# Score operands in another row order: every second and fourth partition instead of neighbours

## The chip, the cores and the metric

The kernel runs on one core of a Trainium2 chip. The metric is device time in microseconds (us): from the first to the last instruction on the device and what lies around it. Before the change the median of three runs is 993.75 us (993.37 to 994.98). The engines are called PE (TensorE, matrix products; PEld is its weight load), ACT (ScalarE), DVE (VectorE), POOL (GpSimd) and SP (SyncE, which issues nearly all DMAs here). SBUF is the on-chip memory of 128 partitions.

## The reference

One decoder layer over x of 8 batches x 512 tokens x 256 channels, in float32, with 16 heads of 16 channels:

```python
x = _layernorm(x + self_attention(x))         # scores q k^T / 4 + relative-position bias, softmax, out projection
x = _layernorm(x + cross_attention(x, ctx))   # scores x ctx^T / 16, softmax; keys and values are ctx itself
x = _layernorm(x + ffn(x))                    # each token goes to one of 8 experts, 256 -> 1024 -> 256
```

The relative-position bias takes one of 32 values per head by the distance of two tokens; from a distance of 91 on it is one constant for each side.

## The kernel before

**Stages.** The 16 attention passes run one after the other: batches 0 to 7 of the self-attention (n = 0 to 7 in the code) and then batches 0 to 7 of the cross attention (n = 8 to 15). After them come the experts, with other code, which the change doesn't touch. A pass has 16 blocks k = 4 g + c: g is a group of four heads, c one of four chunks of 128 keys. For each block PE makes four score products (L511, one for each head, 128 keys x 512 queries), in the self-attention DVE adds the near part of the bias (L874), ACT takes the exponential (L781), and PE weighs the values two blocks behind (L523). The passes are woven together: while batch b is in its blocks, PE also makes q, k and v of batch b + 1 and the output projection of batch b - 1.

**The score operands.** A float32 product is made of rounded parts: q and k are each split into a high and a low part, and the product is hi hi + hi lo + lo hi. The kernel makes this one matmul by stacking the parts along the contraction, that is along the partitions. `kst` (keys) and `qst` (queries) are [128, 8, 512]: an even head lies in partitions 0 to 63 and an odd one in 64 to 127, `SLOTS` = 8 heads in each half. Within a half, before the change:

- rows 0 to 31: `kst` holds k hi and k lo of 16 channels in turn, `qst` holds q hi twice;
- rows 32 to 47: `kst` holds k hi again, `qst` holds q lo;
- rows 48 to 55 (`FAR_ROW`, `FAR_ROWS` = 8): the constant far part of the bias, high and low for each of four key chunks: `kst` has ones where the chunk is, `qst` the bias values;
- row 56 (`SHIFT_ROW`): a constant that is taken off all self scores;
- rows 57 to 63: zeros, not read.

The self-attention multiplies 57 rows (`ROWS`), the cross attention, which has no bias, 48 (`FAR_ROW`).

**Loads.** q and k parts (in the cross attention: parts of x1 and of the context) are first stored to memory (`s_qk`, `s_x1_parts`, `s_ctx_parts`) and loaded back in the stacked form, since heads and channels change places on the way. `load_pair(n, pair)` loads the groups 2 pair and 2 pair + 1, four slots of each half. It issues eight DMAs from SP: for each half, for `kst` and `qst`, one of 32 rows (L320, 256 KB) and one of 16 rows (L321, 128 KB). A row is 8 KB, whole in memory and in SBUF. PE waits for pair 0 at block 0 and for pair 1 at block 8 (`scores`, L503 on). SP may issue the load of a pair when the scores of that pair of the pass before are done and the parts are stored.

**Order.** Each engine has its own program in a fixed order, and semaphores tie them together. SP's order is `load_first`, then `self_body(b)` and `cross_body(c)`: all DMAs of SP pass through one queue in this order, and an SP wait holds up all that stands behind it.

**A second program.** If the sums of the exponentials come out unsound, the whole attention runs again with maxima taken off (`exact`). With the given inputs it doesn't run. It alone calls `no_far_rows` (L379), which overwrites the far rows of `qst` with zeros, and `peek` (L699).

Of the kernel before, what the change touches and what calls it, by code (L numbers as in the profile page):

```python
# [9 lines left out]
F32 = mybir.dt.float32  # L10
# [5 lines left out]
B, N, C = 8, 512, 256  # L16
H, D = 16, 16
P = 128
# [3 lines left out]
PAIRS = G // 2  # L22
# [28 lines left out]

HALF = P // 2
SLOTS = H // 2
FAR_ROW = 3 * D
FAR_ROWS = 2 * NC
SHIFT_ROW = FAR_ROW + FAR_ROWS
ROWS = SHIFT_ROW + 1
SELF_SCALE = D ** -0.5


# [21 lines left out]
def spot(h):  # L82

    return HALF * (h % 2), h // 2


def rank_of(h):
# [22 lines left out]
def attention(nc, io, scratch, kst, qst, strip, split, raw0, w_hi0, w_lo0, plan, ident, minus_half, homes, early):  # L110
# [4 lines left out]
    def sem(name):  # L115
        sems.append(ctx.enter_context(nc.semaphore(name)))
        return sems[-1]

    with ctx:
        probs = sb("probs", [P, KEPT, 4, N])  # L120
        vals = sb("vals", [P, NC, H, 2 * D])
        rows, get_ids, par = early["rows"], early["get_ids"], early["par"]
# [79 lines left out]

        ld_tab, ld_far_in, ld_rows, ld_w, ld_wv, ld_x, ld_rest, ld_earlier = (sem(n) for n in (
            "ld_tab", "ld_far_in", "ld_rows", "ld_w", "ld_wv", "ld_x", "ld_rest", "ld_earlier"))
        rel_mm, rel_sb, st_rel, far_zero, far_hi, far_lo, st_far, ld_far, cleared, st_pad, ld_zeros = (sem(n) for n in (
            "rel_mm", "rel_sb", "st_rel", "far_zero", "far_hi", "far_lo", "st_far", "ld_far", "cleared", "st_pad", "ld_zeros"))
        kst_rows, qst_rows = sem("kst_rows"), sem("qst_rows")
        ld_strip = [sem("ld_strip0"), sem("ld_strip1")]
        qk_mm, qk_hi, qk_lo, v_mm, v_nat, v_ready = (sem(n) for n in (
            "qk_mm", "qk_hi", "qk_lo", "v_mm", "v_nat", "v_ready"))  # L210
        st_parts = [sem(f"st_parts{i}") for i in range(4)]
        ld_pair = [sem(f"ld_pair{i}") for i in range(PAIRS)]
        scored, biased, exped, summed, ot_read, on_ready = (sem(n) for n in (
            "scored", "biased", "exped", "summed", "ot_read", "on_ready"))
# [31 lines left out]
        UNITS = 4 * BLOCKS  # L246
# [48 lines left out]
        def sync_program(sp, exact):  # L295
# [7 lines left out]
            def load_pair(n, pair):  # L303

                wait(sp, scored, UNITS * (n - 1) + 32 * (pair + 1))
                if n < B:
                    for s in st_parts[2 * pair:2 * pair + 2]:
                        sp.wait_ge(s, 16 * (n + 1))
                    k_from, q_from = qkp[n % 2, 1], qkp[n % 2, 0]
                else:  # L310
                    sp.wait_ge(st_ctx, 32 * (n - B + 1))
                    sp.wait_ge(st_xp[pair], 16 * (n - B + 1))
                    k_from, q_from = scratch["ctx_parts"][n - B], scratch["x1_parts"][n - B]
                some = slice(SLOTS // 2 * pair, SLOTS // 2 * (pair + 1))
                for half in range(2):
                    for src, dst in ((k_from, kst), (q_from, qst)):
                        row, at = HALF * half, P * pair + HALF * half
                        each = src[:, at:at + HALF].rearrange("t (d s) n -> d t (s n)", d=D)
                        two = each if dst is kst else bass.AP(each.tensor, each[:, 0].offset, [each.ap[0], [0, 2], each.ap[2]])
                        sp.dma_start(dst[row:row + 2 * D, some, :].bitcast(F32), two).then_inc(ld_pair[pair], 16)  # L320
                        sp.dma_start(dst[row + 2 * D:row + 3 * D, some, :].bitcast(F32), each[:, 0 if dst is kst else 1]).then_inc(ld_pair[pair], 16)  # L321

            def store_ctx(b):
                sp.wait_ge(ctx_split, b + 1)
# [51 lines left out]
                    sp.wait_ge(minus_max, H * n + h + 1)  # L376
                    sp.dma_start(qst[at + SHIFT_ROW:at + SHIFT_ROW + 1, i, :].bitcast(F32), probs[0:1, 1, 0, :]).then_inc(ld_shift, 16)

            def no_far_rows():  # L379

                sp.wait_ge(scored, UNITS * B)
                for half in range(2):
                    row, zero = HALF * half + FAR_ROW, HALF * half + ROWS
                    sp.dma_start(qst[row:row + FAR_ROWS - 1].bitcast(F32), qst[zero:zero + FAR_ROWS - 1].bitcast(F32)).then_inc(ld_zeros, 16)
                    sp.dma_start(qst[row + FAR_ROWS - 1:row + FAR_ROWS].bitcast(F32), qst[zero:zero + 1].bitcast(F32)).then_inc(ld_zeros, 16)

            def self_body(b):
                if exact:
# [35 lines left out]
            def cross_body(c):  # L424
                n = B + c
                if exact:
                    if c == 0:
                        no_far_rows()
                    store_maxima(n)
                if c == 0:  # L430
                    store_x1_parts(B - 2, 1)
                    store_x1_parts(B - 2, 0)
                if c > 1:
                    store_x2(c - 2)
                if c < B - 1:
                    load_context(c + 1)
                load_x1(c)
                if c < B - 1:
                    load_pair(n + 1, 0)
                if c == 0:  # L440
                    store_x1(B - 1)
                if c < B - 1:
                    load_pair(n + 1, 1)
                else:
                    store_x2(c - 1)
                if c == 0:
                    store_x1_parts(B - 1, 1)
                    store_x1_parts(B - 1, 0)
                    sp.wait_ge(biased, UNITS * B)
                    for m in range(2):  # L450
                        sp.dma_start(raw0[:, m, :], io["w_all"][0, :, m]).then_inc(ld_w0, 16)

            def load_first():
                sp.dma_start(table, io["table"]).then_inc(ld_tab, 16)
                sp.dma_start(onehot, io["onehot"]).then_inc(ld_tab, 16)
                sp.dma_start(xT[:], io["xT"][0].rearrange("(c p) n -> p c n", p=P)).then_inc(ld_x, 16)
                weights = io["w_qkvT"].rearrange("(c p) n -> p c n", p=P)
                sp.dma_start(w_qkv[:, :, 0:2 * C], weights[:, :, 0:2 * C]).then_inc(ld_w, 16)
                sp.dma_start(w_qkv[:, :, 2 * C:3 * C], weights[:, :, 2 * C:3 * C]).then_inc(ld_wv, 16)
                sp.wait_ge(rel_sb, 1)  # L460
                sp.dma_start(scratch["rel"], rel_row).then_inc(st_rel, 16)
                far = scratch["far"]
                sp.wait_ge(far_hi, 2)
                sp.dma_start(far[:, 0].rearrange("c h n -> h c n"), far_hi_part).then_inc(st_far, 16)
                sp.wait_ge(far_lo, 2)
                sp.dma_start(far[:, 1].rearrange("c h n -> h c n"), far_lo_part).then_inc(st_far, 16)
                sp.wait_ge(st_rel, 16)
                load_strip(0)
                for i in range(2):
                    store_parts(0, i)  # L470
                sp.wait_ge(st_far, 32)
                sp.wait_ge(qst_rows, 1)
                for half in range(2):
                    row = HALF * half + FAR_ROW
                    sp.dma_start(qst[row:row + FAR_ROWS].bitcast(F32),
                                 far.rearrange("c s h n -> (c s) h n")[:, SLOTS * half:SLOTS * half + SLOTS]).then_inc(ld_far, 16)
                sp.wait_ge(kst_rows, 1)
                load_pair(0, 0)
                for i in range(2, 4):
                    store_parts(0, i)  # L480
                sp.wait_ge(v_mm, 2)
                sp.dma_start(xT[:], io["xT"][1].rearrange("(c p) n -> p c n", p=P)).then_inc(ld_xT, 16)
                load_strip(1)
                sp.wait_ge(kst_rows, 2)
                load_pair(0, 1)
                load_rest()
                sp.dma_start(earlier_f32, io["earlier"]).then_inc(ld_earlier, 16)
# [14 lines left out]
        def tensor_program(pe, exact):  # L502
            def scores(n, k):  # L503
                g, c = divmod(k, NC)
                rows = FAR_ROW if n >= B and not exact else ROWS
                if k in (0, BLOCKS // 2):
                    pe.wait_ge(ld_pair[g // 2], PAIR_LOADS * (n + 1))
                for j in range(4):
                    at, i = spot(4 * g + j)
                    wait(pe, exped, UNITS * n + 4 * k + j - 3)  # L510
                    nc.tensor.matmul(sc[j][:], kst[at:at + rows, i, P * c:P * c + P], qst[at:at + rows, i, :],  # L511
                                     start=True, stop=True).then_inc(scored, 1)
# [186 lines left out]
            def peek(n):  # L699
# [3 lines left out]
                for pair in range(PAIRS):  # L703
                    pe.wait_ge(ld_pair[pair], PAIR_LOADS * (n + 1))
                if n >= B:
                    pe.wait_ge(ld_zeros, 64)
                rows = SHIFT_ROW if n < B else FAR_ROW
                for h in range(H):
                    at, i = spot(h)
                    for c in range(NC):  # L710
# [1270 lines left out]
def shape_constants():  # L1981
# [3 lines left out]
    krows, qrows = np.zeros((2, P, N), np.float32)  # L1985
    for half in range(2):
        for chunk in range(NC):
            row = HALF * half + FAR_ROW + 2 * chunk
            krows[row:row + 2, P * chunk:P * chunk + P] = 1
        krows[HALF * half + SHIFT_ROW] = 1  # L1990
        qrows[HALF * half + SHIFT_ROW] = -SELF_SHIFT / SELF_SCALE
    number = np.tile(np.arange(E, dtype=np.float32), (P, 1))
# [45 lines left out]
```

## Time and profile before

| | |
|---|---|
| runs, median | 993.75 us (993.37 to 994.98) |
| profiled execution, first to last instruction | 990.2 us |
| PE busy | 910.2 us, 92% |
| ACT busy | 751.9 us, 76% |
| DVE busy | 697.2 us, 70% |
| POOL busy | 333.8 us, 34% |
| DMA moved | 174.19 MB, mean 176 GB/s |
| TensorE clock granted, mean | 0.957 of 2.4 GHz |

The profile is of one execution. It has instructions with start and duration, and for an idle stretch what ended it, by the semaphore that came last. A busy PE is one with a matmul in flight, also one that is held up. The last pass of the attention has its last block at about 688 us, and the experts take from some 737 us to the end.

### The profile page before, as it was taken

Reading aid. Unit: us, or ns where it says so; the run is one execution under the profiler, and the core shown is the slowest. Engines: PE = TensorE matmul, PEld = TensorE weight load, DVE = VectorE, ACT = ScalarE, POOL = GpSimd, SP = SyncE. Lnnn points to the kernel's source line nnn. Section 1 sums busy time; section 2 is a strip of 40 time slices with the busy share of each in tenths; the row PEclk is TensorE's granted clock in tenths of the full one; section 3 lists DMA queues with packets and bytes.
Section 4 is the critical chain, followed back from the end, with each engine's and each line's share of the span. In section 5 each row is a group of like instructions: output and inputs, shape, how many; then the busy total and the mean of one; then the engine's idle time right before and its main releaser. Section 6 shows DMA issues by size and latency. Waiting matters only on the chain. (4 is left out here: it accounts for less than half of the span.)

```text
span 990.2 us, 17054 instructions
## 1 busy us (share of the span) xinstructions
PE 910.2 (92%) x5535; PEld 506.6 (51%) x5535; DVE 697.2 (70%) x1821; ACT 751.9 (76%) x1417; POOL 333.8 (34%) x349
## 2 busy tenths in 40 slices
PE   5599999999999999999999999999328999999992
PEld 2133444444444433333343334333228999999992
DVE  5277877877887887546666766657706988888883
ACT  1378788887878787899999989998018888888781
POOL 4043222231304021001021222122434667566663
PEclk9599999999999999999999999999559999999997
DMA  8987779987786959789677877960246445364561
GB/s 223 217 215 184 193 177 267 253 203 219 204 203 181 223 165 186 153 140 259 135 137 158 165 139 124 174 146 23 84 135 234 157 152 222 138 229 169 181 234 37
DMA packets 76888, 174.19 MB, mean 176 GB/s; under 512 B 16881, under 2 KB 38055, under 8 KB 66728
## 3 DMA queue, kind: packets, MB, share of 16 engines
q1 hardware_dynamic: 69960, 158.18, 64.7%
q0 software_dynamic: 6496, 14.16, 4.1%
q8 instruction: 49, 0.80, 0.4%
q14 instruction: 63, 0.52, 0.2%
q10 hardware_dynamic: 320, 0.52, 0.1%
HBM read 124.05 MB, written 53.73 MB: 180 GB/s over the span
## 5 line engine op out<-in xcount | busy, mean ns | idle before, releaser
L781 ACT ACTIVATE probs<-sc 128x512 f32<-128x512 f32 x1024 | 530.4, 611 | 110.6 <-DVE sc L874 84.2
L511 PE MATMUL sc<-qst,kst 57*128 57x512 f32 (+1 forms) x1024 | 259.3, 470 | 12.2 <-DMA qst<-s_qk 10.2
L874 DVE TENSOR_TENSOR sc<-sc,strip 128x308 f32<-128x308 f32 (+1 forms) x512 | 192.3, 429 | 98.0 <-PE sc L511 96.5
L523 PE MATMUL ot<-probs,vals 128*32 128x512 f32 x1600 | 214.8, 609 | 0.1
L511 PEld LDWEIGHTS sc<-qst,kst 57*128 57x128 f32 (+1 forms) x1024 | 118.2, 186 | 163.3 <-ACT probs L781 117.8
L1767 ACT ACTIVATE f_h_hi<-f_h_ps,par 128x384 fp32r<-128x384 f32 x104 | 60.6, 583 | 42.0 <-PE f_h_ps L1678 37.8
L1803 DVE TENSOR_TENSOR f_h_lo<-f_h,f_h_hi 128x384 fp32r<-128x384 f32 x104 | 57.9, 556 | 25.3 <-ACT f_h L1768 25.2
L1911 POOL DMA_INDIRECT out<-f_normed,f_put_ids x39 | 56.0, 1435 | 54.0 <-DVE f_normed L1838 45.2
L880 DVE STREAM_TRANSPOSE turned<-ot 128x512 f32<-128x512 f32 x50 | 35.3, 707 | 48.6 <-PE ot L523 44.3
L1898 POOL DMA_INDIRECT home<-s_x,get_ids x45 | 54.1, 1203 | 38.8 <-DMA get_ids<-s_tokens 20.0
L1342 POOL TENSOR_SCALAR veps<-mv_self 128x4 f32<-128x4 f32 x8 | 1.9, 233 | 184.7 <-DVE mv_self L932 184.7
L523 PEld LDWEIGHTS ot<-probs,vals 128*32 128x32 f32 x1600 | 31.6, 108 | 55.8 <-issue 51.9
L1768 ACT ACTIVATE f_h<-f_h_ps,par 128x384 f32<-128x384 f32 x104 | 60.0, 577 | 0.0
L523 PE MATMUL ms<-probs,vals 128*32 128x512 f32 x448 | 59.5, 604 | 0.0
L1696 PE MATMUL f_y_ps<-w_hi,f_h_hi 128*128 128x256 f32 x168 | 47.3, 281 | 1.1 <-DVE f_h_lo L1803 1.1
L1696 PE MATMUL f_y_ps<-w_hi,f_h_lo 128*128 128x256 f32 x168 | 47.3, 281 | 0.0
L1696 PE MATMUL f_y_ps<-split,f_h_hi 128*128 128x256 f32 x168 | 47.2, 281 | 0.0
L1331 POOL COPY vals<-home 128x256 f32<-128x256 f32 x32 | 12.3, 400 | 95.6 <-PE ot L523 49.7
L1678 PE MATMUL f_h_ps<-f_xn_hi,w_hi 128*128 128x384 f32 x112 | 40.0, 357 | 3.7 <-DVE f_xn_lo L1790 2.0
L1696 PE MATMUL f_y_ps<-kst,f_h_lo 128*128 128x256 f32 x144 | 40.5, 281 | 0.0
L1696 PE MATMUL f_y_ps<-qst,f_h_hi 128*128 128x256 f32 x144 | 40.5, 281 | 0.0
L1696 PE MATMUL f_y_ps<-kst,f_h_hi 128*128 128x256 f32 x144 | 40.4, 281 | 0.0
(181 smaller groups left out, 1669.7 us busy)
## 6 DMA issues: line engine op xcount, KB each, us to landing
s_qk<-w_hi SPq DMA_DIRECT2D x32, 512.0 KB, 7.3
strip<-in_w_all SPq DMA_DIRECT2D x16, 1024.0 KB, 8.6
f_raw<-in_w_all SPq DMA_DIRECT2D x14, 1024.0 KB, 6.1
s_x<-x SPq DMA_DIRECT2D x8, 1026.0 KB, 11.8
kst<-s_qk SPq DMA_DIRECT2D x32, 256.0 KB, 6.2
qst<-s_qk SPq DMA_DIRECT2D x32, 256.0 KB, 7.4
s_x_parts<-split SPq DMA_DIRECT2D x16, 512.0 KB, 3.1
kst<-s_ctx_parts SPq DMA_DIRECT2D x32, 256.0 KB, 6.2
```

The source lines that it names most:

```text
L511: nc.tensor.matmul(sc[j][:], kst[at:at + rows, i, P * c:P * c + P], qst[at:at + rows, i, :], start=True, stop=True).then_inc(scored, 1)
L523: last = nc.tensor.matmul(sums_bank(n, g)[32 * j:32 * j + 32, :], vals[:, c, 4 * g + j, :], probs[:, k % KEPT, j, :], start=(c == 0), stop ...
L781: nc.scalar.activation(probs[:, k % KEPT, j, :], sc[j][:], ACT.Exp, scale=scale).then_inc(exped, 1)
L874: nc.vector.tensor_tensor(sc[j][:, lo:hi], sc[j][:, lo:hi], band_backwards(rank_of(4 * g + j), at, hi - lo), ALU.add).then_inc(biased, 1)
L880: nc.vector.transpose(turned[:].rearrange("p q f -> p (q f)"), sums_bank(n, g)[:]).then_inc(ot_read, 1)
L1678: last = nc.tensor.matmul(h_ps[f % H_BANKS][:], w[s][:, 0, F * d + P * f:F * d + P * f + P], x[s][:, d, :], start=(n == 0), stop=(n == len ...
L1696: last = nc.tensor.matmul(y_ps[t][:], x[at][:, some], w[s][:, 1, col], start=(f == 0 and n == 0), stop=(f == FC - 1 and n == 2))
L1767: nc.scalar.activation(h_hi[at][:], h_ps[f % H_BANKS][:], ACT.Relu, bias=bias).then_inc(h_hi_ready, 1)
L1768: nc.scalar.activation(h[at][:], h_ps[f % H_BANKS][:], ACT.Relu, bias=bias).then_inc(h_full, 1)
L1803: nc.vector.tensor_tensor(h_lo[at][:], h[at][:], h_hi[at][:].bitcast(F32), ALU.subtract).then_inc(h_ready, 1)
L1898: nc.gpsimd.indirect_dma_start(out=rows[s][:, t, :], out_offset=None, in_=rows_of, in_offset=bass.IndirectOffsetOnAxis(ap=get_ids[s][:, ST ...
L1911: nc.gpsimd.indirect_dma_start(out=out_rows, out_offset=bass.IndirectOffsetOnAxis(ap=put_ids[:, STEP * t:STEP * t + 1].bitcast(U32), axis= ...
```

## The change

Within a half the rows lie in another order. The 32 rows of the first load go to every second partition (0, 2, ... 62), the 16 rows of the second load to every fourth from 1 (1, 5, ... 61), the eight far rows to every fourth from 3 (3, 7, ... 31), then seven zero rows (35 to 59), and the shift row is 63. So the self scores now multiply 64 rows, and the cross scores 63 (all but the shift row). In these the far rows have to be zero in the cross attention, and so the first program too now overwrites them once: `no_far_rows` is called by `load_pair` for n = 8, ahead of the eight loads of each pair, and issues four SBUF-to-SBUF copies each time (two of 7 rows, two of 1 row, 8 KB a row). PE waits for these at blocks 0 and 8 of n = 8.

```diff
-FAR_ROW = 3 * D
 FAR_ROWS = 2 * NC
-SHIFT_ROW = FAR_ROW + FAR_ROWS
-ROWS = SHIFT_ROW + 1
+ROWS = HALF
+SHIFT_ROW = ROWS - 1
...
+def pair_rows(half):
+    return slice(HALF * half, HALF * half + HALF, 2)
+
+def third_rows(half):
+    return slice(HALF * half + 1, HALF * half + HALF, 4)
+
+def far_rows(half, start, stop):
+    return slice(HALF * half + 4 * start + 3, HALF * half + 4 * stop, 4)
...
+        ld_zeros = [sem(f"ld_zeros{i}") for i in range(PAIRS)]
...
                 some = slice(SLOTS // 2 * pair, SLOTS // 2 * (pair + 1))
+                if n == B:
+                    no_far_rows(pair, some)
                 for half in range(2):
                     for src, dst in ((k_from, kst), (q_from, qst)):
-                        row, at = HALF * half, P * pair + HALF * half
+                        at = P * pair + HALF * half
...
-                        sp.dma_start(dst[row:row + 2 * D, some, :].bitcast(F32), two).then_inc(ld_pair[pair], 16)
-                        sp.dma_start(dst[row + 2 * D:row + 3 * D, some, :].bitcast(F32), each[:, 0 if dst is kst else 1]).then_inc(ld_pair[pair], 16)
+                        sp.dma_start(dst[pair_rows(half), some, :].bitcast(F32), two).then_inc(ld_pair[pair], 16)
+                        sp.dma_start(dst[third_rows(half), some, :].bitcast(F32), each[:, 0 if dst is kst else 1]).then_inc(ld_pair[pair], 16)
...
-            def no_far_rows():
-
-                sp.wait_ge(scored, UNITS * B)
+            def no_far_rows(pair, some):
+
                 for half in range(2):
-                    row, zero = HALF * half + FAR_ROW, HALF * half + ROWS
-                    sp.dma_start(qst[row:row + FAR_ROWS - 1].bitcast(F32), qst[zero:zero + FAR_ROWS - 1].bitcast(F32)).then_inc(ld_zeros, 16)
-                    sp.dma_start(qst[row + FAR_ROWS - 1:row + FAR_ROWS].bitcast(F32), qst[zero:zero + 1].bitcast(F32)).then_inc(ld_zeros, 16)
+                    for to, start in (slice(0, FAR_ROWS - 1), FAR_ROWS), (slice(FAR_ROWS - 1, FAR_ROWS), FAR_ROWS):
+                        zeros = far_rows(half, start, start + to.stop - to.start)
+                        sp.dma_start(qst[far_rows(half, to.start, to.stop), some, :].bitcast(F32), qst[zeros, some, :].bitcast(F32)).then_inc(ld_zeros[pair], 16)
...
             def scores(n, k):
                 g, c = divmod(k, NC)
-                rows = FAR_ROW if n >= B and not exact else ROWS
+                rows = SHIFT_ROW if n >= B and not exact else ROWS
                 if k in (0, BLOCKS // 2):
                     pe.wait_ge(ld_pair[g // 2], PAIR_LOADS * (n + 1))
+                    if n == B:
+                        pe.wait_ge(ld_zeros[g // 2], 64)
...
         for chunk in range(NC):
-            row = HALF * half + FAR_ROW + 2 * chunk
-            krows[row:row + 2, P * chunk:P * chunk + P] = 1
+            krows[far_rows(half, 2 * chunk, 2 * chunk + 2), P * chunk:P * chunk + P] = 1
```

## Rows read from the trace of the kernel before

**Rows 1.** The page's head: busy us, share of the span, instructions.
```profile
span 990.2 us, 17054 instructions
PE 910.2 (92%) x5535; PEld 506.6 (51%) x5535; DVE 697.2 (70%) x1821; ACT 751.9 (76%) x1417; POOL 333.8 (34%) x349
```
**Rows 2.** Stretches: us, PE, PEld, DVE, ACT, POOL busy, PEclk, DMA share, GB/s.
```profile
312.60:359.00 46.40, 46.34 (x265) 20.26 (x264) 36.48 (x99) 37.37 (x74) 10.42 (x11) 1.00 0.78 193
...
476.80:512.30 35.50, 35.50 (x228) 13.69 (x227) 21.63 (x74) 32.71 (x66) 7.39 (x12) 1.00 0.74 150
```
**Rows 3.** What ended PE's and PEld's idle time before L511: us, times.
```profile
  DMA qst<-s_qk: 11.4, 4
```
**Rows 4.** Timeline, 19 to 37 us: start, duration, engine, line, operation.
```profile
19.25 0.67 SPq L320 DMA_DIRECT2D kst<-s_qk  x1
...
19.64 2.54 PE L577 MATMUL ms<-home,xT 128*128 128x256 f32 x11
...
23.62 0.58 SPq L321 DMA_DIRECT2D qst<-s_qk  x1
24.24 0.94 SPq L300 DMA_DIRECT2D s_qk<-w_hi  x2
...
32.40 1.22 PE L511 MATMUL sc<-qst,kst 57*128 57x512 f32 x4 [10.23 <-DMA qst<-s_qk]
...
36.20 2.08 PE L561 MATMUL ms<-xT,home 128*128 128x512 f32 x2 [2.58 <-DMA xT<-in_xT]
```
**Rows 5.** Timeline, weight loads at block 8 of batches 4 and 6.
```profile
242.92 0.29 PEld L511 LDWEIGHTS sc<-qst,kst 57*128 57x128 f32 x3 [0.42 <-DMA qst<-s_qk]
243.44 0.18 PEld L511 LDWEIGHTS sc<-qst,kst 57*128 57x128 f32 x1 [0.22 <-ACT probs L781]
...
335.63 0.31 PEld L511 LDWEIGHTS sc<-qst,kst 57*128 57x128 f32 x3 [0.33 <-DMA qst<-s_qk]
```
**Rows 6.** Slices of 1 us at the start; last columns PEclk, DMA share, GB/s.
```profile
21.00:22.00 1.00, 1.00 (x6) 0.69 (x4) 0.00 (x0) 0.08 (x1) 0.00 (x0) 1.00 0.88 213
...
23.00:24.00 1.00, 0.00 (x0) 0.00 (x0) 0.00 (x0) 0.00 (x0) 1.00 (x3) 1.00 0.64 115
24.00:25.00 1.00, 0.00 (x0) 0.00 (x0) 0.00 (x0) 0.00 (x0) 0.04 (x1) 0.74 1.42 221
25.00:26.00 1.00, 0.00 (x0) 0.00 (x0) 0.00 (x0) 0.00 (x0) 0.00 (x0) 0.50 0.67 82
...
31.00:32.00 1.00, 0.00 (x0) 0.00 (x0) 0.00 (x0) 0.00 (x0) 0.00 (x0) 0.50 1.02 383
```
**Rows 7.** DMAs into qst: issue on SP in ns, and landing.
```profile
L475 SPq DMA_DIRECT2D qst<-s_far x2: 412/412/412, 14.9 to 15.4; - x2
...
DMA to landing us min/median/max: 5.0/7.7/13.4
```
**Rows 8.** Batch 8: slice after pair 0, block 0, last load, block 8.
```profile
394.00:395.00 1.00, 1.00 (x4) 0.37 (x2) 0.70 (x3) 0.95 (x3) 1.00 (x1) 1.00 0.00 0
...
403.55 1.79 PE L511 MATMUL sc<-qst,kst 48*128 48x512 f32 x4
...
406.90 0.58 SPq L321 DMA_DIRECT2D qst<-s_x_parts  x1
...
424.13 0.73 PE L511 MATMUL sc<-qst,kst 48*128 48x512 f32 x4
```
**Rows 9.** Timeline, a self group of four score matmuls that nothing holds up.
```profile
364.12 0.73 PE L511 MATMUL sc<-qst,kst 57*128 57x512 f32 x4
```
**Rows 10.** A slice of 2 us: the clock returns.
```profile
44.00:46.00 2.00, 2.00 (x8) 0.80 (x6) 0.00 (x0) 0.78 (x2) 0.00 (x0) 0.76 1.11 160
```
**Rows 11.** Timeline of batch 7 around the second fall.
```profile
366.34 1.54 DVE L890 TENSOR_TENSOR normed<-turned,rden 128x256 f32<-128x256 f32 x1
...
369.47 2.46 PE L511 MATMUL sc<-qst,kst 57*128 57x512 f32 x4 [0.69 <-ACT probs L781]
...
375.74 0.87 PE L511 MATMUL sc<-qst,kst 57*128 57x512 f32 x4
```

More of the change, by code:

```diff
@@ L204, in attention @@
             "ld_tab", "ld_far_in", "ld_rows", "ld_w", "ld_wv", "ld_x", "ld_rest", "ld_earlier"))
-        rel_mm, rel_sb, st_rel, far_zero, far_hi, far_lo, st_far, ld_far, cleared, st_pad, ld_zeros = (sem(n) for n in (
-            "rel_mm", "rel_sb", "st_rel", "far_zero", "far_hi", "far_lo", "st_far", "ld_far", "cleared", "st_pad", "ld_zeros"))
+        rel_mm, rel_sb, st_rel, far_zero, far_hi, far_lo, st_far, ld_far, cleared, st_pad = (sem(n) for n in (
+            "rel_mm", "rel_sb", "st_rel", "far_zero", "far_hi", "far_lo", "st_far", "ld_far", "cleared", "st_pad"))
         kst_rows, qst_rows = sem("kst_rows"), sem("qst_rows")
@@ L426, in cross_body @@
                 if exact:
-                    if c == 0:
-                        no_far_rows()
                     store_maxima(n)
@@ L473, in load_first @@
                 for half in range(2):
-                    row = HALF * half + FAR_ROW
-                    sp.dma_start(qst[row:row + FAR_ROWS].bitcast(F32),
+                    sp.dma_start(qst[far_rows(half, 0, FAR_ROWS)].bitcast(F32),
                                  far.rearrange("c s h n -> (c s) h n")[:, SLOTS * half:SLOTS * half + SLOTS]).then_inc(ld_far, 16)
@@ L705, in peek @@
                 if n >= B:
-                    pe.wait_ge(ld_zeros, 64)
-                rows = SHIFT_ROW if n < B else FAR_ROW
+                    for pair in range(PAIRS):
+                        pe.wait_ge(ld_zeros[pair], 64)
+                rows = SHIFT_ROW
                 for h in range(H):
```

## The prediction

> **What bounds the kernel now.** I read the page's head first, then the costly groups, the waits of TensorE on its score operands, the timeline of the start, bandwidth in slices of 1 us, and last the two places where the second kind of load could be late. The page [rows 1] shows TensorE busy for 92% and ScalarE for 76%. In the self-attention half a batch takes 46.4 us and TensorE is busy for 46.3 of them; in the cross half it takes 35.5 us, TensorE is marked busy throughout, but its score matmuls wait in order for the exponentials, which fill 32.7 us of ScalarE [rows 2]. The loads of `kst` and `qst` are not a bound there: they run beside the matmuls of the blocks before. The reader should look for places where the loads do end a wait. There are few: 11.4 us in 4 places, of which one place has 10.2 us [rows 3]. That one is the start of the first batch [rows 4]. The eight loads of pair 0 are issued from 19.25 to 24.20 us, TensorE has finished its projections at 22.2 us, and the first score matmul begins at 32.40 us, after 10.23 us of idling, released by the last `qst` load. The other three places are block 8 of batches 4, 5 and 6, where the weight load for the scores waits 0.42, 0.42 and 0.33 us for pair 1 [rows 5], of which the first and the last stand there.
>
> **Why a load of pair 0 takes that long.** Each of the eight loads goes to one half of the partitions: four carry 256 KB to 32 partitions, four carry 128 KB to 16. Slices of 1 us [rows 6] show 213 to 221 GB/s in the best ones, and 82 to 115 GB/s in the ones between, with DMA engines marked busy for 64% or more. As soon as the load is done and a store of 128 partitions follows, the same engines move 383 GB/s. So the engines could do more; what limits is on the receiving side, and it halves again when the 16-row load is the one in flight. The load drains from about 20.6 to 31.4 us, 10.8 us. Four 32-row loads at 217 GB/s take 262/217 = 1.2 us each, 4.8 us; the four 16-row loads have the other 6.0 us, 1.5 us each (87 GB/s).
>
> **Change 1: other partitions in the load.** Sizes, numbers of rows and numbers of DMAs in a load stay. The 16-row load goes from 16 neighbours to every fourth partition of 64, the 32-row load from 32 neighbours to every second of 64. I take it that where the rows lie sets the rate, and that the 16-row load then runs at the rate of the 32-row one, 131/217 = 0.6 us. That saves 4 x (1.5 - 0.6) = 3.6 us by the remainder just worked out; by the slice rate of 115 GB/s (1.14 us) it saves 4 x 0.54 = 2.2 us. A cap comes from issuing: the last load is issued at 24.20 us, and no `qst` load landed in under 5.0 us [rows 7], so the matmul can't begin before 29.2 us, a saving of 3.2. Below, the bound is nothing saved. I take 2.5 us, near the lower working, because slices of 115 and 82 mix both kinds. The 32-row load I leave at 217: nothing shown here goes to every second partition.
>
> The Trainium skill's page "SBUF — State Buffer", section "Door 1: The DMA port swizzle", says that rows 0 to 63 reach the same 8 ports as rows 0 to 31, and rows 0 to 15 only 4, at about 27 GB/s a port. The slices of 213 to 221 GB/s for 32 rows [rows 6] agree with its 218. It speaks against any gain for the 32-row loads, though they are spread over twice the distance; for the 16-row ones it would give 128 KB over 4 ports against 8, an estimate of 4 x 0.6 = 2.4 us a load.
>
> What stands behind the loads in the same queue are the store of parts 2 and 3 (issued at 24.24 us), the load of x of batch 1 and the second strip load [rows 4]; they come earlier by as much. TensorE's next wait, 2.58 us for x at 36.20 us, therefore moves as a whole and gives nothing back. The next thing that could be late is pair 1 of batch 0, issued when those stores land; it also moves.
>
> **Change 2: pair 1, batches 4 to 6.** The load of pair 1 also shortens by about 2.5 us. The waits there add up to 0.42 + 0.42 + 0.33 = 1.17 us [rows 5], the most that can go. The next releaser is right behind: within the same block a later weight load waits 0.22 us for ScalarE. I take 0.5 us. All other loads land before they are wanted, and gain nothing.
>
> **Change 3: eight small copies.** Ahead of the loads of batch 8 (the first cross batch) SP now issues four copies for each pair, from zero rows to the eight rows that held the far bias. A load of eight rows took SP 0.41 us to issue [rows 7], a pair load 0.58 us [rows 4], so each pair's loads are issued 1.6 to 2.3 us later. Each copy is of 7 rows or 1, of 8 KB a row, and the load they delay drains 2.5 us faster. With pair 0 landed, the queue is empty from 394 us, and the pair is wanted at 403.55 us: 9.5 us of cover. The last load of pair 1 is issued at 406.90 us, landing at 415.2 us with the median of 7.7 us or at 420.9 with the longest of 13.4; it is wanted at 424.13 us [rows 7, 8]. The cover is 3.2 us at the worst. What is queued on SP behind pair 1 are the stores of the x1 parts and the loads of x1 and of pair 0 of batch 9, all wanted a batch later. Cost nothing; with no cover it would be 2.3 us. TensorE's two added waits at batch 8 are for copies that landed before the loads.
>
> **Change 4: more rows in the matmuls.** The self scores go from 57 to 64 rows and the cross scores from 48 to 63. Groups of four score matmuls that nothing holds up took 0.73 us with 57 rows [rows 9] and 0.73 us with 48 (the last of [rows 8]). So rows cost nothing between these two; beyond 57 I have no row, but 57 and 64 stay within one half. Between the bounds, 0.01 us either way for each of 256 groups would be 2.6 us either way; I take 0. In the cross half ScalarE would hide it.
>
> **Clock.** TensorE falls from 2.4 to 1.2 GHz after it runs dry at 22.2 us (0.74 in the slice from 24 us, then 0.50 [rows 6]), and it is back between 44 and 46 us (0.76) [rows 10]. If the return moves with the work, the 2.5 us pass through whole. If it stays where it is, TensorE does the last 2.5 us before it at half speed and loses 1.25 us. A second, short fall stands in batch 7: DVE's division of the sums takes 1.54 us, TensorE then waits 0.69 us for an exponential, and from block 4 to block 5 pass 6.3 us (369.47 to 375.74) [rows 11], against 46.4/16 = 2.9 in batch 6. So 3.4 us hang on it.
>
> **The sum.** Span 990.2 - 2.5 - 0.5 = 987.2 us. The median of the runs shown, 993.75 us, lies 3.55 us above the span; I keep that distance: 993.75 - 3.0 = 990.75, say 990.8 us.
>
> **Rivals.**
> 1. Place doesn't matter, number does: a 16-row load is slow since each DMA engine has one row of it. The slices fit this as well (half the rows, half the rate). Then the order of rows is worth nothing and the time is 993.7 us. Against it: both kinds run far under the 383 GB/s that the same engines reach into memory, so something beyond the engines limits. Chance 0.14.
> 2. The clock keeps half: 993.75 - 3.0 + 1.25 = 992.0 us. Chance 0.15.
> 3. The fall of batch 7 goes away as the work shifts against it: 990.75 - 3.4 = 987.4 us. For it: batch 6, with the same work on DVE, ran at full clock throughout [rows 2]. Against: the gap itself is tied to work, which only moves. Chance 0.12.
> 4. Slower: writes to strided partitions are slower than to neighbours. With a fifth more for each load (2.2 us), the start loses 2.2 and block 8 of batches 4, 5 and 6, which has no slack at all [rows 5], loses it each time: 993.75 + 4 x 2.2 = 1002.5 us. Any lengthening decides at once there, as those waits are already above zero. No row shows a strided write. Chance 0.07.
>
> The forecast itself has 0.52, with a range of its own of 989.5 to 991.8 (start 1.7 to 3.2, pair 1 0 to 1.1). The range for all goes down to the third rival and up to no change: 987.3 to 993.8 us. A change of 0.2% is 2.0 us, about what a measurement can tell from none. Faster by more than that (under 991.8): nearly all of the forecast, the third rival and under half of the second, 0.67. Within: the first, the rest of the second, 0.25. Slower: the fourth and a new clock fall, 0.08.
>
> **What would show it.** Right: slices of the start without the dips to 82 and 115 GB/s; the first score matmul at about 29.9 us; 1.2 us slices of the same 217 GB/s on the 32-row loads; no wait on `qst` at block 8; batch time in the cross half unchanged at 35.5 us; the fall of batch 7 still there. Wrong: the matmul still at 32.4 us (rival 1); landing times of `kst` and `qst` over 7 us and waits on them in each self batch (rival 4); the first matmul late in batch 8, or cross groups of four longer than 0.73 us.

## The result

The changed kernel takes 986.1 us (median of 5 runs, 984.68 to 988.44), the one before 994.98 us in the same runs. The ratio is 0.9907 with a 95% interval of 0.9881 to 0.9933. In a second set of runs it was 988.72 us against 996.82 us, ratio 0.9916 (0.9899 to 0.9932). So the change brings 8 to 9 us where 3 were forecast, and the time lies 1.2 us below the range.

The head of the page after:

```profile
span 983.3 us, 17063 instructions
PE 907.9 (92%) x5535; PEld 505.3 (51%) x5535; DVE 697.2 (71%) x1821; ACT 752.1 (76%) x1417; POOL 333.6 (34%) x349
```

Busy times are nearly those of before [rows 1]: TensorE's is 2.3 us less, at a mean granted clock of 0.962 instead of 0.957, the others differ by at most 0.2 us (PEld by 1.3). No engine got less work, and a score matmul still takes 493 ns in the median. In the timeline of the start (start, duration, engine and line) the first load and the last one of pair 0, the first score matmul and the wait behind it answer to [rows 4]:

```profile
18.81 0.62 SPq L337 DMA_DIRECT2D kst<-s_qk  x1
...
23.26 0.59 SPq L338 DMA_DIRECT2D qst<-s_qk  x1
...
28.76 1.22 PE L526 MATMUL sc<-qst,kst 64*128 64x512 f32 x4 [6.01 <-DMA qst<-s_qk]
...
32.39 2.08 PE L576 MATMUL ms<-xT,home 128*128 128x512 f32 x2 [2.41 <-DMA xT<-in_xT]
```

The matmul comes at 28.76 us instead of 32.40. The wait for x of batch 1 stays as it was (2.41 against 2.58 us) and has moved along. Slices of 1 us (last columns: clock, DMA share, GB/s), as in [rows 6]:

```profile
21.00:22.00 1.00, 1.00 (x7) 0.87 (x6) 0.00 (x0) 0.60 (x1) 0.00 (x0) 1.00 1.05 279
...
23.00:24.00 1.00, 0.00 (x0) 0.00 (x0) 0.00 (x0) 0.38 (x1) 0.46 (x2) 1.00 0.96 189
24.00:25.00 1.00, 0.00 (x0) 0.00 (x0) 0.00 (x0) 0.00 (x0) 0.62 (x2) 1.00 0.97 229
...
26.00:27.00 1.00, 0.00 (x0) 0.00 (x0) 0.00 (x0) 0.00 (x0) 0.00 (x0) 0.50 0.93 180
```

The dips to 82 and 115 GB/s are gone; from 21 to 28 us each slice has 180 to 279 GB/s. (A slice counts the packets that start in it.) In the trace's DMA packets the 192 rows of pair 0 are in flight for 7.7 us (20.21 to 27.87), before for 10.8 (20.68 to 31.47). Of the 32 pair loads of the program each took 7.3 to 9.0 us, before 8.9 to 13.9.

What ended PE's idle time before the scores, SP's issue of the copies in ns, and the landing of all `qst` DMAs in us, to [rows 3] and [rows 7]; then the weight load at block 8 of batch 4, to [rows 5]:

```profile
L401 SPq DMA_DIRECT2D qst<-qst x8: 521/672/845, 376.7 to 399.2; - x8
...
  DMA qst<-s_qk: 6.0, 1
...
DMA to landing us min/median/max: 4.0/5.4/7.4
...
237.83 0.31 PEld L526 LDWEIGHTS sc<-qst,kst 64*128 64x128 f32 x3 [0.33 <-issue]
```

Stretches of batch 6, of batch 7, of a cross batch, and the slice in which the clock is back, to [rows 2] and [rows 10]:

```profile
38.00:40.00 2.00, 2.00 (x13) 0.60 (x12) 1.62 (x4) 1.40 (x4) 0.00 (x0) 0.83 1.08 238
307.60:354.00 46.40, 46.34 (x265) 20.27 (x264) 36.52 (x99) 37.35 (x74) 10.43 (x11) 1.00 0.67 193
354.00:397.90 43.90, 42.39 (x218) 15.19 (x217) 35.80 (x96) 34.31 (x67) 8.58 (x9) 0.96 0.61 172
471.20:506.70 35.50, 35.50 (x229) 13.66 (x228) 21.63 (x74) 32.66 (x66) 7.38 (x12) 1.00 0.63 151
```

The reader should see what did not change: batch 6 takes 46.4 us and the cross batch 35.5, with the same engines equally busy. Only the DMA share sank (0.78 to 0.67, 0.74 to 0.63). The gain of the profile, 6.8 us of span, stands at the start (3.64 us up to the first score matmul), in batch 0 (47.41 us long against 48.94), in batch 7 (43.82 against 44.51), and 0.8 us behind the last score matmul.

### The profile page after: what moved, and what is told of

Its sections match the earlier page's. It is cut to its first block and busy times, and to the rows that moved or that the text cites. A ratio compares the mean times of both kernels' runs of the same rounds, so it can differ in the third digit from the quotient of the medians.

```text
span 983.3 us, 17063 instructions
## 1 busy us (share of the span) xinstructions
PE 907.9 (92%) x5535; PEld 505.3 (51%) x5535; DVE 697.2 (71%) x1821; ACT 752.1 (76%) x1417; POOL 333.6 (34%) x349
## 5 line engine op out<-in xcount | busy, mean ns | idle before, releaser
L526 PE MATMUL sc<-qst,kst 64*128 64x512 f32 (+1 forms) x1024 | 259.2, 468 | 7.9 <-DMA qst<-s_qk 6.0
L526 PEld LDWEIGHTS sc<-qst,kst 64*128 64x128 f32 (+1 forms) x1024 | 117.7, 185 | 158.8 <-ACT probs L797 119.4
L1927 POOL DMA_INDIRECT out<-f_normed,f_put_ids x39 | 55.9, 1434 | 53.9 <-DVE f_normed L1854 45.2
L896 DVE STREAM_TRANSPOSE turned<-ot 128x512 f32<-128x512 f32 x50 | 35.4, 708 | 49.4 <-PE ot L538 45.1
```

The source lines that it names most:

```text
L896: nc.vector.transpose(turned[:].rearrange("p q f -> p (q f)"), sums_bank(n, g)[:]).then_inc(ot_read, 1)
L1927: nc.gpsimd.indirect_dma_start(out=out_rows, out_offset=bass.IndirectOffsetOnAxis(ap=put_ids[:, STEP * t:STEP * t + 1].bitcast(U32), axis= ...
```

## The experiments

A word on what is compared: each kernel was timed beside the kernel before on the same chip, and has a trace of one execution.

**The changed kernel again.** 

> The changed kernel again, beside the kernels below. The profile after showed a span of 983.3 us, and the spans of its five runs went from 982.9 to 986.6. Both theories expect 985 to 988 us, first score matmul at 28.8 us, batch 0 in 47.4 us, and that the clock is back at about 38.7 us. If the parts that are not at the start (0.7 us in batch 7, 0.9 us after the attention) are scatter, they differ here.

Measured: 988.72 us, ratio 0.9916 (0.9899 to 0.9932); first score matmul at 28.99 us, batch 0 in 47.96 us, clock back at 38.3 us. Batch 7 took 44.91 us this time and the stretch behind the last score matmul 302.80 us (300.12 in the first profile). So those two are scatter of one execution, the start is not. The time is 0.7 us above the 985 to 988 expected.

**Everything but the order.**

```diff
 def pair_rows(half):
-    return slice(HALF * half, HALF * half + HALF, 2)
+    return slice(HALF * half, HALF * half + 2 * D)
 def third_rows(half):
-    return slice(HALF * half + 1, HALF * half + HALF, 4)
+    return slice(HALF * half + 2 * D, HALF * half + 3 * D)
 def far_rows(half, start, stop):
-    return slice(HALF * half + 4 * start + 3, HALF * half + 4 * stop, 4)
+    return slice(HALF * half + 3 * D + start, HALF * half + 3 * D + stop)
```

> The changed kernel with everything it brings (64 and 63 rows in the matmuls, eight copies ahead of batch 8, two more waits) but the rows in the old order: 32 neighbours, 16 neighbours, then the far rows, zeros and the shift row. Theory (the place of the rows sets the rate of the loads): the time of the kernel before, ratio 0.998 to 1.002, first score matmul at 32.4 us, drain of pair 0 10.8 us. Rival (the gain comes from something else in the change, such as the number of rows in the matmul or code): the time of the kernel after, ratio about 0.991.

Measured: 995.16 us, ratio 0.9967 (0.9945 to 0.9990). The start, from its timeline and its slices:

```profile
35.81 1.22 PE L526 MATMUL sc<-qst,kst 64*128 64x512 f32 x4 [12.89 <-DMA qst<-s_qk]
...
24.00:25.00 1.00, 0.00 (x0) 0.00 (x0) 0.00 (x0) 0.00 (x0) 0.79 (x3) 1.00 0.87 115
...
27.00:28.00 1.00, 0.00 (x0) 0.00 (x0) 0.00 (x0) 0.00 (x0) 0.00 (x0) 0.50 0.30 33
```

The slow slices are back, and with them the late start. The load drained in 13.3 us and the matmul came even later than the 32.4 us expected (the kernel before reaches 35.8 us too, in the table below). The time is a little under that of before (by 0.3%, its interval ends at 0.1%), which stays unexplained. The 64 and 63 rows and the copies are not where the gain comes from: what is left of the change is the order of the rows.

**Only the 16-row loads spread.** `pair_rows` as in the diff above, `third_rows` every second of the other 32 partitions (`slice(HALF * half + 2 * D, HALF * half + HALF, 2)`), far rows between them.

> The 32-row loads go to neighbours as before; only the 16-row loads are spread, over every second of the other 32 partitions. Theory (only the 16-row load was held back by where it lies; the 32-row load runs at 217 GB/s in either order): the time of the kernel after, ratio 0.989 to 0.993, slices of the start without dips under 180 GB/s, first score matmul at 28.8 us. Rival (spreading the 32-row load over 64 partitions brings a part): between, 989 to 992 us, first score matmul at 30 us or later.

Measured: 989.65 us, ratio 0.9933 (0.9918 to 0.9949), and

```profile
29.09 1.22 PE L526 MATMUL sc<-qst,kst 64*128 64x512 f32 x4 [6.37 <-DMA qst<-s_qk]
...
22.00:23.00 1.00, 0.72 (x4) 0.30 (x2) 0.00 (x0) 0.24 (x1) 0.00 (x0) 1.00 1.05 156
...
24.00:25.00 1.00, 0.00 (x0) 0.00 (x0) 0.00 (x0) 0.00 (x0) 0.60 (x2) 1.00 1.15 262
...
26.00:27.00 1.00, 0.00 (x0) 0.00 (x0) 0.00 (x0) 0.00 (x0) 0.00 (x0) 0.50 0.91 180
```

Its 32 pair loads take 7.2 to 8.9 us, as with the full change, and pair 0 7.8 us against 7.7. So the 16-row loads were what was slow, and spreading the 32-row loads adds nothing that the trace shows. The numbers don't all fall on the theory's side: one slice has 156 GB/s where none under 180 was expected, the ratio lies just over the expected 0.989 to 0.993, and 989.65 us is a time that the rival allowed. The rival's late matmul (30 us or later) didn't come. The interval of the ratio overlaps that of the changed kernel (0.9899 to 0.9932), so a small share of the 32-row loads in the time is not excluded.

**Both halves in one DMA.** The new order has the two halves at one step through all 128 partitions, so a load can cover both, and a pair takes four DMAs instead of eight:

```diff
-        PAIR_LOADS = 8 * 16
+        PAIR_LOADS = 4 * 16
...
-                for half in range(2):
-                    for src, dst in ((k_from, kst), (q_from, qst)):
...
-                        sp.dma_start(dst[pair_rows(half), some, :].bitcast(F32), two).then_inc(ld_pair[pair], 16)
+                for src, dst in ((k_from, kst), (q_from, qst)):
+                    each = src[:, P * pair:P * pair + P].rearrange("t (d s) n -> d t (s n)", d=2 * D)
...
+                    sp.dma_start(dst[0:P:2, some, :].bitcast(F32), two).then_inc(ld_pair[pair], 16)
+                    sp.dma_start(dst[1:P:4, some, :].bitcast(F32), each[:, 0 if dst is kst else 1]).then_inc(ld_pair[pair], 16)
```

> The new order makes the two halves one evenly stepped set of partitions, so each load of kst and qst is one DMA of 64 or 32 rows over both halves: four DMAs for a pair instead of eight, same bytes. Theory (the receiving side limits: a half takes 217 GB/s, and the halves are separate): the load drains at 350 to 400 GB/s, in 4.0 to 4.8 us instead of 7.7, the first score matmul comes at about 26 us, and the time is 2 to 3 us under the kernel after. Rival (217 GB/s is a limit of loads of 8 KB rows from memory, whatever the partitions): the drain stays at 7.7 us, and the time is that of the kernel after.

Measured: 987.77 us, ratio 0.9910 (0.9893 to 0.9926), that of the changed kernel.

```profile
28.76 1.22 PE L524 MATMUL sc<-qst,kst 64*128 64x512 f32 x4 [5.59 <-DMA qst<-s_qk]
...
22.00:23.00 1.00, 1.00 (x6) 0.69 (x4) 0.00 (x0) 0.07 (x1) 0.00 (x0) 1.00 0.73 295
23.00:24.00 1.00, 0.17 (x1) 0.00 (x0) 0.00 (x0) 0.60 (x1) 0.04 (x1) 1.00 0.99 410
...
25.00:26.00 1.00, 0.00 (x0) 0.00 (x0) 0.00 (x0) 0.00 (x0) 0.04 (x1) 1.00 0.59 164
```

A slice of 410 GB/s, all of it packets for `kst` and `qst`, shows that 217 GB/s is the limit of one half, not of the loads. But slices of 164 stand between, pair 0 still took 7.0 us where 4.0 to 4.8 were expected (later pairs 4.1 to 7.1), and its first load was issued only at 19.92 us, so the first matmul is no earlier. The theory had the limit right and the gain wrong. Why the rate doesn't hold, this run doesn't show.

**The two halves in turn.** The two `for` lines of the load are swapped.

> The changed kernel with its eight loads of a pair in another order: half 0 and half 1 in turn, instead of four loads of half 0 and then four of half 1. Theory A (each half takes 217 GB/s on its own, and the engines can have rows for both in flight): drain 5 to 6.5 us instead of 7.7, first score matmul 1 to 2 us earlier, 1 to 2 us under the changed kernel. Theory B (all 16 engines work on one load at a time): drain 7.7 us, the time of the changed kernel.

Measured: 985.96 us, ratio 0.9902 (0.9870 to 0.9934); first score matmul at 28.93 us, pair 0 in 7.1 us, the others in 6.9 to 8.5 us. That is theory B but for a few tenths, and no time that can be told from the changed kernel. The Trainium skill's page "SBUF — State Buffer", section "Can I just issue two DMAs to hit both halves?", says that two DMAs, one for each half, give only 6% over one, and that all ports are reached only by one transfer over all 128 partitions. This kernel's trace agrees with the first (pair 0 in 7.1 us against 7.7, 7% less), and the slice of 410 GB/s under "Both halves in one DMA" with the second.

**The kernel before, profiled again.** 

> The kernel before, profiled again, to see how much of the profile scatters: in its first profile the first score matmul stood at 32.4 us, batch 0 took 48.9 us and batch 7 took 44.5 us. Theory A (the start and the clock in batch 0 give most of the gain): first matmul at 32 us or later, batch 1 begins at 81 to 82 us, as against 76.2 to 76.9 in four kernels with spread 16-row loads. Theory B (the first profile was an unlucky one): batch 1 begins at 78 us or earlier.

Measured: 994.13 us beside 995.21 us, ratio 0.9988 (0.9959 to 1.0018). First matmul at 32.74 us, batch 0 in 47.97 us, batch 1 begins at 80.7 us: theory A.

**A late start.** Ahead of pair 0 of batch 0 the changed kernel loads two tiles more, 1 MB that nothing reads. VectorE and GpSimd wait for them before batch 0.

```diff
+                sp.dma_start(onrm[:], io["ctxT"][0].rearrange("(c p) n -> p c n", p=P)).then_inc(ld_more, 16)
+                sp.dma_start(xb[:], io["x"][1].rearrange("(c p) n -> p c n", p=P)).then_inc(ld_more, 16)
                 load_pair(0, 0)
...
+            dve.wait_ge(ld_more, 32)
...
+            pool.wait_ge(ld_more, 32)
```

> The changed kernel with 1 MB more to load (two tiles of 128 partitions, used by nobody) ahead of the first pair load, about 2.8 us at 380 GB/s. All other loads keep the new order. Theory A (the gain sits in the start, and later loads are hidden): the first score matmul at 31.5 us, and the time is 2.5 to 3.5 us above the changed kernel, with the clock back later by about as much. Theory B (the shorter drain of all 32 pair loads brings the gain): within 1 us of the changed kernel.

Measured: 990.52 us, ratio 0.9952 (0.9932 to 0.9973), 3.6 and 4.5 us above the changed kernel's ratios (0.9916 and 0.9907), more than the 2.5 to 3.5 of theory A and far from theory B's 1 us. First matmul at 31.31 us. Its trace has a fall of the clock within batch 0 that the others lack, so this run delays more than the start alone:

```profile
54.00:57.00 3.00, 1.88 (x11) 0.52 (x10) 2.53 (x6) 1.47 (x4) 3.00 (x2) 1.00 0.40 146
57.00:60.00 3.00, 3.00 (x11) 0.77 (x10) 1.38 (x4) 2.55 (x6) 2.92 (x3) 0.52 1.07 332
```

Batch 0 took 51.3 us with it and batch 1 began at 82.6 us. Batch 7, without its usual fall, gave back some of that (42.2 us).

**A light start.** The old order, and in the first pair load each 16-row load brings one row. That leaves out 15 of 16 products of k hi with q lo, in the first two head groups of batch 0 alone.

```diff
...
+                        third, last = third_rows(half), each[:, 0 if dst is kst else 1]
+                        if (n, pair) == (0, 0):
+                            third, last = slice(third.start, third.start + 1), last[0:1]
...
```

> The old order (32 and 16 neighbours), but in the very first pair load each 16-row load brings 1 row; the low parts of q in the first two head groups of batch 0 are mostly left out, nothing else. All other loads keep the slow order. Theory A (the gain sits in the start): this pair drains in 5 to 7 us, the first score matmul comes at 26 to 28 us, and the time is 984 to 989 us though 31 of 32 pair loads are as slow as before. Theory B (later loads matter): at most a third of the gain, 992 us or more.

Measured: 988.3 us, ratio 0.9937 (0.9911 to 0.9963). First matmul at 27.92 us, batch 1 begins at 75.9 us, the other pair loads take 8.8 to 13.7 us. So some two thirds of the gain (0.63% of 0.84 to 0.93%) come by the first load alone, with 31 slow ones behind it. This load is lighter than that of the changed kernel and drains in 6.4 us against 7.7, so the share is rather an upper one. Both runs say theory A for the main part. The slow loads behind the first are not free, though: in this trace pair 1 of batch 4 came late, and batch 4 took 47.8 us instead of 46.4:

```profile
27.92 1.22 PE L529 MATMUL sc<-qst,kst 64*128 64x512 f32 x4 [5.75 <-DMA qst<-s_qk]
...
239.22 0.73 PE L529 MATMUL sc<-qst,kst 64*128 64x512 f32 x4 [1.64 <-DMA qst<-s_qk]
```

**Group 0 first.** On top of the kernel with both halves in one DMA, the very first pair is loaded in two pieces:

```diff
+                pieces = [(0, 4, ld_pair[pair])] if (n, pair) != (0, 0) else [(0, 2, ld_group), (2, 4, ld_pair[pair])]
...
+                if n == 0 and k == 0:
+                    pe.wait_ge(ld_group, PAIR_LOADS)
...
```

> Loads over both halves as in the kernel both_halves, and the very first pair is loaded in two pieces, the four slots' first two (group 0) ahead of the others (group 1); the score matmuls of block 0 wait for group 0 alone, those of block 4 for group 1. If the gain sits in the start, half the bytes are needed for block 0, so the first score matmul comes at 25.5 to 27 us instead of 28.8, and the time is 1.5 to 3 us under the changed kernel, ratio 0.987 to 0.990. If the next wait (x of batch 1, behind the loads in the queue) takes over, the first matmul is early and the time is that of the changed kernel.

Measured: 985.85 us, ratio 0.9903 (0.9870 to 0.9937).

```profile
24.95 0.89 PE L530 MATMUL sc<-qst,kst 64*128 64x512 f32 x4 [2.78 <-DMA qst<-s_qk]
32.78 2.08 PE L580 MATMUL ms<-xT,home 128*128 128x512 f32 x2 [6.94 <-DMA xT<-in_xT]
```

The matmul is 3.8 us earlier and nothing is won: the next wait, for x of batch 1, grew from 2.41 to 6.94 us. The second outcome of the expectation came. What counts at the start is when the whole row of DMAs up to that x has drained, not when the first matmul begins. The other traces agree: the matmul on x of batch 1 begins at 35.2 to 39.0 us in seven traces of the kernel before and at 32.4 to 33.1 in four of the changed one, and batch 1 follows 42.8 to 45.1 us later in all of them.

**Single executions of the two kernels.** 

> A look at the kernel before, to see how the drain of pair 0 and the clock of batch 0 scatter from execution to execution. Theory (the drain of 16 neighbours is slow in each, and the stretch at half clock in batch 0 is longer, at different lengths): drain over 10.5 us, first score matmul 32 to 36 us, batch 1 begins 80.5 to 82 us. Rival (one execution is like the other and the profile alone differs from the median): 81.3 us again, and no difference in the clock.

> As the look before it: drain over 10.5 us, batch 1 begins at 80.5 to 82 us; by the rival the same numbers as in the first profile.

> A look at the changed kernel: drain of 7.5 to 8.0 us, first score matmul at 28.7 to 29.1 us, batch 1 begins at 76 to 77.2 us.

> Four traces of the kernel before lie at 990.1 to 991.1 us of span, while the spans of its other executions reach from 988.2 to 998.3 us at a lower clock. Theory A (the loads of the old order are late in some block of the attention, TensorE runs dry and its clock falls): a look over 993 us of span has a fall to half clock in batches 1 to 6, or a longer one in batch 0, with a wait on kst or qst before it. Theory B: it is in the experts, behind the attention, and has nothing to do with the loads.

> As the look before it: by A a fall of the clock in the attention with a wait on the pair loads ahead of it, by B a longer stretch behind the last score matmul (over 302 us).

> As the two looks before it: by A a fall of the clock in the attention behind a wait on kst or qst, by B over 302 us behind the last score matmul.

> The changed kernel beside them: by A no fall in batches 1 to 6 and batch 1 begins at 76 to 77.2 us; by B the stretch behind the last score matmul scatters as it does before, 300 to 303.3 us.

All traces of the two kernels, from their timelines (us):

| | first score matmul | batch 1 begins | batches 1 to 6 | batch 7 | 8 to the last score | behind it | span |
|---|---|---|---|---|---|---|---|
| before, first profile | 32.4 | 81.3 | 277.7 | 44.5 | 285.7 | 301.0 | 990.2 |
| before_again | 32.7 | 80.7 | 277.7 | 45.3 | 285.3 | 301.1 | 990.1 |
| look_before_1 | 35.7 | 81.9 | 277.9 | 45.2 | 285.4 | 300.1 | 990.4 |
| look_before_2 | 35.3 | 81.4 | 277.8 | 45.2 | 285.8 | 301.0 | 991.1 |
| look_before_3 | 35.7 | 81.8 | 279.0 | 43.8 | 285.4 | 301.1 | 991.2 |
| look_before_4 | 31.6 | 78.0 | 278.4 | 44.5 | 285.3 | 302.1 | 988.4 |
| look_before_5 | 35.8 | 81.9 | 278.6 | 44.9 | 288.3 | 302.1 | 995.8 |
| after, first profile | 28.8 | 76.2 | 277.9 | 43.8 | 285.4 | 300.1 | 983.3 |
| after_again | 29.0 | 77.0 | 277.8 | 44.9 | 285.4 | 302.8 | 987.8 |
| look_after | 29.5 | 77.0 | 277.8 | 44.7 | 285.4 | 300.4 | 985.3 |
| look_after_2 | 29.0 | 76.6 | 277.9 | 45.1 | 285.4 | 301.3 | 986.1 |

The means of the seven and the four: first matmul 34.2 and 29.1, batch 1 at 81.0 and 76.7, span 991.0 and 985.6. Of the 5.4 us, 4.3 are won by the start of batch 1. look_before_1 and look_before_2 came as expected in the drain (13.4 and 13.1 us) and in the start of batch 1. Of the next three only look_before_5 is over the 993 us that their expectations speak of. That longest execution, 995.8 us, shows where more can go. It has a POOL wait for x behind the pair load, a PE wait behind that, and a fall of the clock in the last batch of the attention, where eight matmuls that elsewhere take 1.06 us took 1.93:

```profile
82.56 0.61 POOL L1404 CAST x_hi<-x 128x512 fp32r<-128x512 f32 x1 [6.69 <-DMA x<-in_xT]
...
84.67 0.47 PE L561 MATMUL ms<-x_hi,split 128*128 128x512 f32 x1 [0.89 <-POOL x_lo L1406]
...
685.00:690.00 5.00, 5.00 (x24) 2.67 (x24) 2.02 (x5) 2.06 (x4) 3.84 (x4) 0.56 0.01 0
...
686.38 1.93 PE L523 MATMUL ot<-probs,vals 128*32 128x512 f32 x8
```

In look_before_4 it is pair 1 of batch 4 that came late, at block 8:

```profile
240.58 0.30 PEld L511 LDWEIGHTS sc<-qst,kst 57*128 57x128 f32 x4 [1.29 <-DMA qst<-s_qk]
240.58 0.73 PE L511 MATMUL sc<-qst,kst 57*128 57x512 f32 x4 [0.89 <-DMA qst<-s_qk]
```

Of theory A the first part holds: a load of x stood behind a slow pair load and held up batch 1, and a slow pair 1 held up batch 4. The fall at 685 us has no wait on a pair load ahead of it, so A doesn't explain it. B is not what parts the two kernels in these traces: behind the last score matmul both scatter alike, 300 to 303 us.

## Why the prediction was wrong

Direction and mechanism came as forecast: the place of the rows sets the rate of the 16-row load, and most of the gain is at the start. The step that failed is the size of the start term in change 1 ("I take 2.5 us"), and with it the low end of the range. The first score matmul came 3.6 us earlier in the first pair of profiles and 5.1 us by the means of all traces, and 4.3 us of that were left when batch 1 began. Of the rest of the gain a part is open (below).

- **The drain.** Forecast 2.5 us shorter, measured 3.1 (10.8 to 7.7). The working by the remainder (3.6) and the one by the slice rate (2.2) bracket it; I leaned to the wrong one.
- **The cap.** I let the matmul begin at 29.2 us at the earliest: 24.20 us and the shortest landing of a `qst` load, 5.0 us [rows 7]. But 24.20 is where the issue ends, and a landing counts from where it begins, 23.62 us. The cap was 28.6 us, a saving of 3.8 and not 3.2. (The landings in change 3 have the same slip, 0.6 us too late.) The matmul came at 28.76 us, with the last load issued 0.36 us earlier and landed after 5.4 us. Nor was the 5.0 us a safe bound: it is a landing of the old order, and after the change the shortest is 4.0 us.
- **One profile for the median.** The first matmul at 32.4 us was one of the early ones: of seven traces four have it at 35.3 to 35.8 us. The gain there is 34.2 - 29.1 = 5.1 us by the means, of which batch 0 gives 0.8 back. That is 2.6 us more than the 2.5 forecast, the largest part of the miss that the traces show. No row ahead of the prediction could show it; the width for it was missing.
- **The clock.** Rival 2 had the clock come back too late and cost 1.25 us. In the first pair of profiles it came back 6.3 us earlier for a start 3.6 us earlier (slices of 44 and 38 us), so batch 0 shrank by 1.5 us. That was the luck of this pair: over all traces it grew by 0.8. The fall in batch 7 is there in all eleven, so rival 3 didn't come. Its price of 3.4 us was too high: in the traces of both_halves and delayed the fall is absent, and batch 7 took 42.3 and 42.2 us, against 43.8 to 45.3, so 1.5 to 3.1 us less.
- **Pair 1.** Forecast 0.5 us from three waits of 0.33 to 0.42 us [rows 5]. They are gone, and batch 4 takes 46.40 us, before 46.39. The weight loads then waited for the issue and ScalarE instead. In this pair of profiles it was worth nothing: the waits were of weight loads alone, and no matmul behind them had waited for `qst`. In others of the kernel before it was worth something: in look_before_3 and look_before_4 the same waits added up to about 1.1 and 1.3 us, and batch 4 took 46.8 and 47.0 us. And in look_before_3 and look_before_5 the x behind a slow pair load came late and batch 1 took 46.6 us instead of 45.8, which I had missed. Together batches 1 to 6 are 0.6 to 1.3 us longer in three of seven traces, and in none of the four after, which is 0.3 us by the means.
- **The copies.** SP took 2.86 and 2.73 us for each four, over the 1.6 to 2.3 forecast, and the cover held: block 8 of batch 8 begins 20.6 us after block 0, as before.
- **More rows.** No cost, as forecast:

```profile
359.12 0.73 PE L526 MATMUL sc<-qst,kst 64*128 64x512 f32 x4
...
403.14 0.73 PE L526 MATMUL sc<-qst,kst 63*128 63x512 f32 x4
```

- **Rivals 1 and 4** are out: the number of rows in a load stayed and its rate rose, and no load got slower.

Open: the traces show 5.4 us, the timed runs 8 to 9. Time at 1.2 GHz can be taken as 2 x (1 - clock) x span. It is 85, 86 and 91 us on average in the three sets of timed executions of the kernel before (28, 11 and 17), and 83 us in its seven traces. The changed kernel spent 76 and 77 us in its timed executions and 77 in its traces. Within the three sets each such us goes with 0.54, 0.33 and 0.38 us of span. So the 3 to 8 us more of it in the timed executions than in the traces go with some 1 to 3 us of span, an estimate. That can be a good part of the rest, but not shown to be all of it. Which stretch falls in those executions, and whether slow loads are the cause, no trace here shows.

## What to carry to other kernels

Look at the slices of a load, not at its mean. Here the GB/s halved while the DMA engines stayed busy, the destination was the limit, and where the rows lie was free speed. Count the gain only where a load ends a wait that matters. Here 31 of 32 pair loads cost nothing in most executions, and the next DMA in the same queue caps what the first can win. And profile the kernel before more than once ahead of sizing a start: one early or late DMA moved it by 4 us.

## What the runs showed of the hardware that was not expected

- 16 neighbouring partitions took 82 to 115 GB/s and 16 spread over their half 180 to 279 together with the 32-row loads; both halves in one DMA reached 410 GB/s in a slice, but the first load as a whole took 7.0 us against 7.7 (later ones 4.1 to 7.1 against 7.3 to 9.0).
- The same load in the same order drained in 9.9 to 13.4 us from one execution to another (seven traces of the kernel before), with 16 rows spread in 7.2 to 7.7 us (four traces): the scatter shrank from 3.5 to 0.5 us with the slow rows gone. What makes the old order scatter stays open.
- TensorE's clock fell from 2.4 to 1.2 GHz between 685 and 690 us (0.56 in that slice), in the last batch of the attention, in one of eleven traces, with TensorE marked busy throughout. The cause stays open.
